# A transformer layer on eight cores: the first ternary operation shared between GpSimd and VectorE, and the first operands loaded in pieces of 512 tokens

## The chip, the cores and the metric

The kernel runs on all 8 cores of one Trainium2 chip. Each core computes one of the 8 sequences of the batch, so that the cores run the same program and exchange nothing. A core has five engines that matter here: TensorE (PE), VectorE (DVE), ScalarE (ACT), GpSimd (POOL) and SyncE (SP, which only issues transfers). The metric is the device time of the slowest core in microseconds.

## The reference, cut to what matters

```python
# L0_attn_x: (8, 2048, 1024); 16 heads of 64; grouped linear layers, 8 groups of 128
qkv = grouped_linear(x, w_qkv)                 # q scaled by 1/8
out = softmax(q @ k.T) @ v
x = layernorm(x + grouped_linear(out, w_proj, b_proj))

def weight_quant(w):                           # one scale for a whole matrix
    scale = 1.0 / clip(mean(abs(w)), 1e-05)
    return clip(round(w * scale), -1.0, 1.0) / scale
def act_quant(x):                              # one scale for a token
    scale = 127.0 / clip(max(abs(x), axis=-1), 1e-05)
    return clip(round(x * scale), -128.0, 127.0) / scale
def bitlinear(x, w): return act_quant(x) @ weight_quant(w).T

h = silu(bitlinear(x, w_gate)) * bitlinear(x, w_up)    # 1024 -> 4096
x = layernorm(x + bitlinear(h, w_down))                # 4096 -> 1024
```

## The kernel before, in words

Attention is cut into 16 pairs of two heads and 1024 queries (P = 0 to 15), each into two units of 512 queries, each unit into 16 steps of 128 keys: 512 steps. A step (`emit_st`, `emit_pv`) is two matmuls for scores, one exponential of 128x1024 on ACT, two matmuls for the denominators and two for the values. After 16 steps DVE normalizes the unit (`norm`: two transposes, a copy, a reciprocal) and POOL multiplies and stores it (AO). The first 256 steps also compute q, k and v of each pair (`qkv_unit`: matmuls on TensorE, a cast from PSUM on DVE); for the second 256 steps k, q and v are loaded back from HBM.

The three feed-forward matrices wg, wu and wd are numbered 0, 1, 2. Each is 32 tiles of 128x1024 float32 (0.5 MB). Since the scale needs the mean over the matrix, every tile is loaded twice or kept: first DVE sums its absolute values ("sum", `TENSOR_REDUCE asum`), later two operations make it ternary ("tern"). The first multiplies by the scale and rounds to int8 (tile G), the second limits to -1 and 1 and writes fp8 (tiles wgq, wuq, wdq). Before the change both are DVE's for matrices 0 and 1, and the first is ACT's for matrix 2. Loads go to 30 staging slots, 22 to 29 of which lie on the input of q, k and v and are free only when the first 256 steps are over.

What is issued when follows from a list (`order`) of sums, terns and casts of x, each with its slot, and from credit: `weight_step` takes the next entries of the list as long as the credit lasts, `att_weights` adds a pace for every step of attention, and `tick` adds 0.8 at each small piece of feed-forward work. The queues are in order, so an entry whose load is late holds whatever stands behind it on its engine. `load_more` issues the load for a slot when the slot's last use has been issued; loads keep the list's order.

In the second half of the kernel a sequence of blocks is issued, and the remaining 256 attention steps are spread over them: P t (projection, first layer norm and quantizing of token tile t), GU t (gate and up, 8 parts of 16 matmuls), X t (a load) and D t (down). GU t needs the quantized tile t of P t; D t needs all of wdq.

Of the kernel before, what the change touches and what calls it, by code (L numbers as in the profile page):

```python
# [101 lines left out]
def build():  # L102
# [147 lines left out]
    def wcols(g, n=1):  # L250
        return slice(384 * g, 384 * (g + n))

    for n, (g, s_, lo) in enumerate(((2, 6, 0), (0, 6, 384), (5, 7, 0))):
        t_w[g] = sp.dma(sem(f"w0{n}"), stage[s_][:, lo:lo + 384], wqkv_d[:, wcols(g)])
    first = ((2, 0), (0, 0), (5, 0), (2, 1), (0, 1), (5, 1))
    for n, (g, hf) in enumerate(first):
        t_xT[(g, hf)] = sp.dma(sem(f"x0{n}"), stage[n][:, :], xT_d[g][:, 1024 * hf:1024 * hf + 1024])
    for g, s_, lo in ((2, 6, 0), (0, 6, 384), (5, 7, 0)):
        t_w[g] = act.do(lambda e, g=g, s_=s_, lo=lo: e.copy(
            wqkv_sb[:, wcols(g)], stage[s_][:, lo:lo + 384]), t_w[g])  # L260
        stage_tok[s_] = t_w[g]
    t_first = t_xT[(5, 1)]

    def cast_x(n):
        g, hf = first[n]
        dst = xT_sb[:, g, 1024 * hf:1024 * hf + 1024]
        if n in (0, 3, 4):
            t_xT[(g, hf)] = act.do(lambda e: e.copy(dst, stage[n][:, :]), t_xT[(g, hf)])
        else:
            t_xT[(g, hf)] = dve.do(lambda e: e.tensor_copy(dst, stage[n][:, :]), t_xT[(g, hf)])  # L270
        stage_tok[n] = t_xT[(g, hf)]

    for n in range(3):
        cast_x(n)
    for g, n in ((3, 2), (6, 2), (1, 1)):
        t = pool.dma(sem(f"w1{g}"), wqkv_sb[:, wcols(g, n)], wqkv_d[:, wcols(g, n)], t_first)
        for k in range(n):
            t_w[g + k] = t
# [822 lines left out]
```

How the kernel before makes its waits and increments, by code:

```python
    def replay(self, e):  # L90
        for fn, a, b, n in self.ops:
            if fn is None:
                e.wait_ge(a, b)
                continue
            ins = fn(e)
            if a is not None:
                ins.wait_op(a[0].handle, a[1], "sem-ge")
            if b is not None:
                ins.then_inc(b, n)
```

## Time and profile before

| | before |
|---|---|
| median of 3 runs (lowest to highest) | 1289.11 us (1284.99 to 1289.66) |
| profiled execution: its time, span of the slowest core | 1290.59 us, 1289.0 us |
| spans of the eight cores | 1278.8 to 1289.0 us |
| busy: PE, DVE, ACT, POOL | 1149.7, 911.7, 616.9, 117.4 us |
| granted TensorE clock, mean of the cores | 0.966 to 0.970 |

Busy is the time in which an engine executes. Idle time of an engine is only a loss where the engine sets the pace: ACT through the first 256 attention steps (an exponential takes 1.02 us), TensorE after them. The profiled core is core 4, and times in the text are from the start of its span.

### The profile page before, as it was taken

The page shows a single profiled execution, that of the slowest core. Times are in us where ns is not written, and L with a number is a line of the kernel's source. Part 1 is how long each engine was busy: PE and PEld are TensorE (multiplying, and loading weights), DVE is VectorE, ACT ScalarE, POOL GpSimd, SP SyncE. Part 2 cuts the span into 40 slices and gives each one's busy share as a digit, 9 for nine tenths or more (in the row PEclk, how much of TensorE's full clock was granted, in tenths as well). Part 3 has the DMA queues.
Part 4 walks back from the last instruction along what each step waited for, and adds up shares of the span by engine and source line. Part 5 has one row for each costly group of instructions (what it writes and reads, how often), then busy time and mean ns, then how long its engine had stood idle before and what let it go on. Part 6 is the DMA issues. An engine that isn't in the chain of part 4 may idle for free.

```text
span 1289.0 us, 17877 instructions; the slowest of 8 cores (1278.8 to 1289.0 us)
## 1 busy us (share of the span) xinstructions
PE 1149.7 (89%) x6465; PEld 455.1 (35%) x6502; DVE 911.7 (71%) x1797; ACT 616.9 (48%) x679; POOL 117.4 (9%) x146
## 2 busy tenths in 40 slices
PE   3888998884898886599999999999999999999997
PEld 0333333321333222233333333333444444444443
DVE  4878889977899874474664547353789777977774
ACT  3798998884454487555555555554011111110110
POOL 1222112220001000010010001000000000000000
PEclk8999999997899898799999999999999999999999
DMA  8999934569799757242323223020523333233313
GB/s 237 307 326 316 325 102 158 176 195 318 239 250 226 208 138 241 90 92 65 92 70 78 86 39 117 5 70 1 145 89 81 89 82 99 72 89 66 82 34 82
DMA packets 129031, 179.74 MB, mean 139 GB/s; under 512 B 90033, under 2 KB 90801, under 8 KB 128946
## 3 DMA queue, kind: packets, MB, share of 16 engines
q1 hardware_dynamic: 120050, 149.52, 41.1%
q0 software_dynamic: 8896, 29.08, 7.4%
q8 instruction: 55, 0.90, 0.3%
q14 instruction: 30, 0.25, 0.1%
HBM read 127.41 MB, written 30.93 MB: 123 GB/s over the span
## 4 chain that ended last, share of the span: by engine, by line
PE 66%; DVE 13%; DMA 12%; ACT 5%; issue 4%; SPq 0%; POOL 0%; DVEq 0%; ACTq 0%; POOLq 0%
PE ps L802 32%; PE ps L897 16%; DMA stage<-wu 6%; PE ps L553 6%; PE ps L571 6%; PE ps L578 5%; ACT P L559 4%; DMA stage<-wd 3%; DVE asum L417 2%; DVE G L434 1%; ACT G L430 1%; DMA stage<-wg 1%; DMA stage<-xT 1%; DVE wgq L440 1%; DVE h L814 1%
## 5 line engine op out<-in xcount | busy, mean ns | idle before, releaser
L559 ACT ACTIVATE P<-ps 128x1024 bf16<-128x1024 f32 x512 | 492.5, 1021 | 236.6 <-PE ps L553 234.9
L808 ACT ACTIVATE T<-ps,tsc 128x512 f32<-128x512 f32 x128 | 88.0, 687 | 376.3 <-PE ps L802 330.5
L802 PE MATMUL ps<-wgq,xqT 128*128 128x512 fp8e4 x1024 | 249.2, 383 | 15.2 <-DVE hm L840 5.2
L802 PE MATMUL ps<-wuq,xqT 128*128 128x512 fp8e4 x1024 | 250.0, 384 | 8.7 <-DVE h L814 8.6
L897 PE MATMUL ps<-wdq,hqT 128*128 128x512 fp8e4 x1024 | 229.9, 380 | 1.3 <-DVE wdq L440 1.3
L571 PE MATMUL ps<-P,onesb 128*64 128x512 bf16 x1024 | 206.3, 399 | 14.2 <-DVE DT L594 14.2
L553 PE MATMUL ps<-Q,K 64*128 64x512 bf16 x1024 | 175.0, 389 | 44.1 <-ACT P L559 34.7
L578 PE MATMUL ps<-P,V 128*64 128x512 bf16 x1024 | 199.9, 386 | 0.9 <-DVE RC L598 0.5
L802 PEld LDWEIGHTS ps<-wuq,xqT 128*128 128x128 bf16 x1024 | 97.0, 99 | 142.0 <-issue 35.3
L802 PEld LDWEIGHTS ps<-wgq,xqT 128*128 128x128 bf16 x1024 | 95.8, 98 | 144.9 <-issue 39.9
L897 PEld LDWEIGHTS ps<-wdq,hqT 128*128 128x128 bf16 x1024 | 97.4, 98 | 129.8 <-issue 17.8
L417 DVE TENSOR_REDUCE asum<-stage 128x1 f32<-128x1024 f32 x96 | 115.0, 1208 | 21.0 <-DMA stage<-wu 15.1
L810 DVE SCALAR_TENSOR_TENSOR T<-T,ps 128x512 f32<-128x512 f32 x128 | 87.1, 680 | 58.2 <-ACT T L808 57.9
L814 DVE SCALAR_TENSOR_TENSOR h<-ps,csc,T 128x512 bf16<-128x512 f32 x128 | 95.5, 746 | 43.6 <-PE ps L802 38.7
L902 DVE SCALAR_TENSOR_TENSOR Y<-ps,sdc,Y 128x512 f32<-128x512 f32 x32 | 23.8, 747 | 117.7 <-PE ps L897 112.9
L571 PEld LDWEIGHTS ps<-P,onesb 128*64 128x64 bf16 x1024 | 58.2, 110 | 128.2 <-issue 104.1
L553 PEld LDWEIGHTS ps<-Q,K 64*128 64x128 bf16 x1024 | 42.3, 94 | 152.9 <-issue 147.7
L831 DVE TENSOR_REDUCE hm<-h 128x1 f32<-128x512 bf16 x128 | 85.1, 680 | 1.7
L611 POOL TENSOR_TENSOR AO<-U,RB 128x512 bf16<-128x512 f32 x28 | 37.2, 1327 | 439.2 <-DVE RB L600 438.9
L578 PEld LDWEIGHTS ps<-P,V 128*64 128x64 bf16 x1024 | 59.5, 112 | 30.8 <-issue 5.7
L434 DVE TENSOR_SCALAR G<-stage,wst 128x1024 int8<-128x1024 f32 x64 | 49.7, 776 | 13.4 <-DMA stage<-wu 9.8
L594 DVE STREAM_TRANSPOSE DT<-ps 128x512 f32<-128x512 f32 x32 | 22.8, 712 | 34.0 <-PE ps L571 33.7
(95 smaller groups left out, 703.1 us busy)
## 6 DMA issues: line engine op xcount, KB each, us to landing
stage<-wu SPq DMA_DIRECT2D x64, 512.0 KB, 12.2
stage<-wd SPq DMA_DIRECT2D x58, 512.0 KB, 5.5
stage<-wg SPq DMA_DIRECT2D x42, 512.0 KB, 19.1
stage<-xT SPq DMA_DIRECT2D x16, 512.0 KB, 13.6
XB<-x SPq DMA_DIRECT2D x16, 512.0 KB, 5.3
xp_s<-XB SPq DMA_DIRECT2D x16, 512.0 KB, 2.6
Y<-xp_s SPq DMA_DIRECT2D x16, 512.0 KB, 4.3
y<-Y SPq DMA_DIRECT2D x16, 512.0 KB, 2.6
```

The costliest lines, as they stand in the source:

```text
L417: t = dve.do(lambda e, w=w, k=k, src=src: e.tensor_reduce(asum[:, 32 * w + k:32 * w + k + 1], src[:, :], AX.X, ALU.add, apply_absolute_val ...
L434: t = dve.do(lambda e, w=w, src=src, b=b: e.tensor_scalar(G1[b][:, :], src[:, :], wst[:, 8 * w + 2:8 * w + 3], 1.0, ALU.mult, ALU.min), g1 ...
L553: t = pe.do(lambda e, lo=lo, h=h: e.matmul(bank(sb + h), K_sb[buf][lo:lo + 64, 128 * kc:128 * kc + 128], Q_sb[buf][lo:lo + 64, 512 * qc:51 ...
L559: exp_tok[i] = act.do(lambda e: e.activation(P_sb[i % 4][:, :], bank(sb, 2), AF.Exp, bias=-C0, scale=0.125), pv_tok.get(i - 4), t)
L571: t = pe.do(lambda e, h=h: e.matmul(ps[64 * h:64 * h + 64, 2560:3072], onesb[:, 64 * h:64 * h + 64], P_sb[i % 4][:, 512 * h:512 * h + 512] ...
L578: t = pe.do(lambda e, h=h: e.matmul(ps[64 * h:64 * h + 64, 2048:2560], V_sb[buf][:, kc, 64 * h:64 * h + 64], P_sb[i % 4][:, 512 * h:512 * ...
L802: tp = pe.do(lambda e, ic=ic, w=w, bk=bk: e.matmul(bank(bk), xqT[b][:, ic, :], W_sb[w][:, 8 * q + ic, sl], start=(ic == 0), stop=(ic == 7) ...
L808: ta = act.do(lambda e: e.activation(T[:, :], bank(gb), AF.Tanh, bias=0.0, scale=tsc[:, t:t + 1]), tp, T_free[k], sc_tok[t])
L810: tg = dve.do(lambda e: e.scalar_tensor_tensor(T[:, :], T[:, :], 1.0, bank(gb), ALU.add, ALU.mult), ta)
L814: th = dve.do(lambda e: e.scalar_tensor_tensor(h_sb[b][:, hs], bank(ub), csc[:, t:t + 1], T[:, :], ALU.mult, ALU.mult), tg, h_free[b], tp, ...
L831: hm_tok[t] = dve.do(lambda e: e.tensor_reduce(hm[:, 8 * (t % 2) + oc:8 * (t % 2) + oc + 1], h_sb[t % 2][:, 512 * oc:512 * oc + 512], AX.X ...
L897: tp = pe.do(lambda e, jc=jc, bk=bk, sl=sl: e.matmul(bank(bk), hqT[b][:, jc, :], W_sb[2][:, jc, sl], start=(jc == 0), stop=(jc == 31)), *p ...
```

## The change

It has six parts. (1) At the start, the weights of the first pair come in three transfers of 128 columns and its x in 12 pieces of 512 tokens, one of them on ACT's queue; DVE casts two pieces, GpSimd ten, and ACT's casts of x are gone. The bias transfer and its five operations on DVE now stand behind these. (2) Of every four first ternary operations of wg and wu three are GpSimd's and one DVE's, with four G tiles for two; for wd all are GpSimd's and ACT has none. (3) The second operation (`limit`) is issued two or three entries after the first. (4) The loads of wu go around a ring of 12 slots, not 8; the slots on the input of q, k and v are freed at step 230 and not at 256. (5) AT, the operand of the projection, has two buffers, loaded one tile further ahead, with one buffer RB in exchange. (6) The paces are 0.5 (first 40 steps), 0.57 and 0.6 for 0.55, 0.75 and 0.95; attention alone ends at step 252, not 256; and the ternary tiles of wd are all asked for at the first X block.

```diff
+    for n, (c, co) in enumerate(((8, 1024), (0, 0), (16, 2048))):
+        t_w[c] = act.dma(sem(f"w0{n}"), stage[6][:, 128 * n:128 * n + 128], wqkv_d[:, co:co + 128])
+    pieces = ((2, 0), (0, 0), (5, 0), (2, 1), (5, 1), (2, 2), (5, 2), (2, 3), (5, 3), (0, 1), (0, 2), (0, 3))
+    for n, (g, j) in enumerate(pieces):
+        t_x4[(g, j)] = (act if n == 1 else sp).dma(
+            sem(f"x0{n}"), stage[n // 2][:, 512 * (n % 2):512 * (n % 2) + 512],
+            xT_d[g][:, 512 * j:512 * j + 512])
...
+    def cast_x(n):
+        g, j = pieces[n]
+        q = dve if n < 2 else pool
+        stage_tok[n // 2] = t_x4[(g, j)] = q.do(lambda e: e.tensor_copy(
+            xT_sb[:, g, 512 * j:512 * j + 512],
+            stage[n // 2][:, 512 * (n % 2):512 * (n % 2) + 512]), t_x4[(g, j)])
...
-    order += [("tern", 1, k, k % 8, True) for k in range(16)]
-    order += [("tern", 0, k, k % 8, True) for k in range(22, 24)]
+    ring = list(range(8)) + [18, 19, 20, 21]
+    order += [("tern", 1, k, ring[k % 12], True) for k in range(16)]
+    order += [("tern", 0, 22, 4, True), ("tern", 0, 23, 5, True)]
...
-            if hold[0] and w == 2:
+            if hold[0] and s_ >= 22:
                 return
...
             if kind == "sum":
+                while second:
+                    yield limit()
...
-            if w == 2:
-                t = act.do(lambda e, w=w, src=src, b=b: e.activation(
-                    G1[b][:, :], src[:, :], AF.Identity, bias=0.0, scale=wst[:, 8 * w + 2:8 * w + 3]),
...
-            g1_tok[b] = dve.do(lambda e, w=w, k=k, b=b: e.tensor_scalar(
-                W_sb[w][:, k, :], G1[b][:, :], -1.0, 1.0, ALU.max, ALU.min, saturate=False), t, extra)
+            own = w < 2 and b == 3
+            t = (dve if own else pool).do(lambda e, w=w, src=src, b=b: e.tensor_scalar(
+                G1[b][:, :], src[:, :], wst[:, 8 * w + 2:8 * w + 3], 1.0, ALU.mult, ALU.mult),
+                g1_tok[b], t_stat[w], load_tok.get(o))
             used(o, t)
+            if own:
+                yield 0.8, None
+            second.append((w, k, b, t))
+            if len(second) > 2:
+                yield limit()
...
+    def limit():
+        w, k, b, t = second.popleft()
+        g1_tok[b] = dve.do(lambda e: e.tensor_scalar(
+            W_sb[w][:, k, :], G1[b][:, :], -1.0, 1.0, ALU.max, ALU.min, saturate=False),
+            t, t_qkv_last[0] if w == 2 else None)
+        t_tern[(w, k)] = g1_tok[b]
+        return 0.75, None
...
-            pace = 0.55 if 0 not in t_red else 0.75 if ast[0] < 230 else 0.95
+            pace = 0.5 if ast[0] < 40 else 0.57 if 0 not in t_red else 0.6
...
-    for i in range(0, 256, 2):
+    for i in range(0, 252, 2):
...
+        if i == 230:
+            hold[0] = False
+            for s_ in range(22, 30):
+                stage_tok[s_] = t_qkv_last[0]
+            load_more()
...
-            need_weights(2, 31)
+            if t == 0:
+                for k in range(32):
+                    need_weights(2, k)
```

Three places of the resulting order follow. The first is SP's queue at the start of the program; stage is the staging slot, bf the tile of the bias. Before:

```order
L82 DMA bf<-bproj 1x1024
L82 DMA stage_108<-wqkv 128x384 x2
L82 DMA stage_109<-wqkv 128x384
L82 DMA stage_102<-xT 128x1024
L82 DMA stage_103<-xT 128x1024
```

And of the change:

```order
L82 DMA stage_106<-xT 128x512 x2
L82 DMA stage_107<-xT 128x512 x2
L82 DMA stage_108<-xT 128x512 x2
L82 DMA stage_109<-xT 128x512 x2
L82 DMA bf<-bproj 1x1024
```

The bias transfer has moved from the head of the queue to behind eleven pieces of x (its first three pieces are left out here).

The second place is DVE's queue at the start, of the change; rows with bf are the bias, K and Q are the first keys and queries, which the first scores need, and asum is a sum.

```order
L253 CAST xT_sb<-stage_104 128x512 [waits x01]
L266 MEMSET b_63 128x1024
L268 CAST b_63<-bf 1x1024 [waits dve,bias0]
L269 TENSOR_TENSOR bf<-bf,b_63 1x1024 [waits dve]
L270 CAST bmid<-bf 1x1024 [waits dve]
L271 TENSOR_TENSOR bf<-bf,bmid 1x1024 [waits dve]
L272 CAST blo<-bf 1x1024 [waits dve]
L502 CAST K_47<-ps 128x512 [waits pe]
L508 CAST Q_51<-ps 128x512 [waits pe]
```

Before, the five bias operations stood ahead of the first cast of x; now they stand between it and the first keys.

The third place is DVE's queue at the first ternary tiles, at step 150 or so. Before:

```order
L434 TENSOR_SCALAR G_69<-stage_102,wst 128x1024
L440 TENSOR_SCALAR wgq<-G_69 128x1024 [waits dve]
L434 TENSOR_SCALAR G_70<-stage_103,wst 128x1024
L440 TENSOR_SCALAR wgq<-G_70 128x1024 [waits dve]
L482 CAST V_50<-ps 128x512 [waits pe]
```

And of the change:

```order
L450 TENSOR_SCALAR wgq<-G_70 128x1024 [waits pool]
L434 TENSOR_SCALAR G_73<-stage_107,wst 128x1024
L450 TENSOR_SCALAR wgq<-G_71 128x1024 [waits pool]
L502 CAST K_48<-ps 128x512 [waits pe]
L450 TENSOR_SCALAR wgq<-G_72 128x1024 [waits pool]
L493 CAST V_50<-ps 128x512 [waits pe]
L450 TENSOR_SCALAR wgq<-G_73 128x1024 [waits dve]
```

Three of four first operations have left this queue, and each second one that follows them waits for GpSimd.

## Rows read from the trace of the kernel before

**Rows 1.** ScalarE's timeline: start, duration, instruction, idle time before it and its releaser.
```profile
16.83 1.94 ACT L559 ACTIVATE P<-ps 128x1024 bf16<-128x1024 f32 x2 [5.88 <-PE ps L553]
...
36.44 1.94 ACT L559 ACTIVATE P<-ps 128x1024 bf16<-128x1024 f32 x2 [10.19 <-PE ps L553]
...
303.15 1.94 ACT L559 ACTIVATE P<-ps 128x1024 bf16<-128x1024 f32 x2 [15.10 <-PE ps L553]
```

**Rows 2.** VectorE's timeline, normalizations after steps 144, 224 and 240.
```profile
183.10 0.72 DVE L594 STREAM_TRANSPOSE DT<-ps 128x512 f32<-128x512 f32 x1 [0.69 <-PE ps L571]
...
270.18 0.70 DVE L594 STREAM_TRANSPOSE DT<-ps 128x512 f32<-128x512 f32 x1
...
298.68 0.71 DVE L594 STREAM_TRANSPOSE DT<-ps 128x512 f32<-128x512 f32 x1
```

**Rows 3.** Busy time by stretch, cut at normalizations and at first tanh of GU blocks.
```profile
core 4: us, PE busy (x) PEld busy (x) DVE busy (x) ACT busy (x) POOL busy (x), PEclk, DMA share, GB/s
183.10:270.20 87.10, 76.35 (x544) 28.43 (x550) 84.92 (x133) 77.61 (x81) 16.98 (x18) 1.00 0.45 137
332.90:381.80 48.90, 48.00 (x283) 17.90 (x283) 47.30 (x79) 28.40 (x32) 2.96 (x3) 1.00 0.92 268
381.80:444.60 62.80, 52.80 (x283) 18.74 (x283) 57.16 (x94) 28.42 (x33) 6.25 (x8) 0.92 0.83 222
444.60:550.20 105.60, 75.24 (x409) 26.98 (x410) 60.65 (x120) 71.26 (x74) 6.59 (x8) 0.89 0.58 160
550.20:624.30 74.10, 72.11 (x419) 26.68 (x420) 41.08 (x96) 40.05 (x44) 6.61 (x8) 1.00 0.29 72
```

**Rows 4.** VectorE's timeline: bias operations, and the last first-pair cast of x.
```profile
2.62 0.68 DVE L240 CAST b<-bf 1x1024 bf16<-1x1024 f32 x1 [0.36 <-DMA bf<-bproj]
...
6.55 0.68 DVE L244 CAST blo<-bf 1x1024 bf16<-1x1024 f32 x1
...
22.73 0.69 DVE L270 CAST xT_sb<-stage 128x1024 bf16<-128x1024 f32 x1 [3.64 <-DMA stage<-xT]
```

**Rows 5.** Groups by form, VectorE from 183 to 270 us: busy, mean ns.
```profile
L434 DVE TENSOR_SCALAR G<-stage,wst 128x1024 int8<-128x1024 f32 x38 | 29.2, 769 | 0.0
```

**Rows 6.** VectorE's timeline, one ternary tile after another.
```profile
245.50 0.69 DVE L440 TENSOR_SCALAR wuq<-G 128x1024 fp8e4<-128x1024 int8 x1
246.11 0.75 DVE L434 TENSOR_SCALAR G<-stage,wst 128x1024 int8<-128x1024 f32 x1
246.89 0.69 DVE L440 TENSOR_SCALAR wuq<-G 128x1024 fp8e4<-128x1024 int8 x1
```

**Rows 7.** Groups of GpSimd, 26 to 270 us: busy, mean ns, idle before.
```profile
L611 POOL TENSOR_TENSOR AO<-U,RB 128x512 bf16<-128x512 f32 x13 | 17.1, 1318 | 52.7 <-DVE RB L600 52.4 <-POOL xT_sb L412 0.2
...
L412 POOL CAST xT_sb<-stage 128x1024 bf16<-128x1024 f32 x10 | 10.5, 1046 | 19.2 <-DMA stage<-xT 19.1
```

**Rows 8.** Timeline of all engines, 254 to 257 us.
```profile
254.19 0.71 DVE L434 TENSOR_SCALAR G<-stage,wst 128x1024 int8<-128x1024 f32 x1
...
254.42 1.60 POOL L611 TENSOR_TENSOR AO<-U,RB 128x512 bf16<-128x512 f32 x1 [11.49 <-DVE RB L600]
...
254.93 1.64 DVE L440 TENSOR_SCALAR wuq<-G 128x1024 fp8e4<-128x1024 int8 x1
```

**Rows 9.** Timelines of VectorE and TensorE between the two halves.
```profile
307.05 0.68 DVE L730 TENSOR_TENSOR XB<-ps,XB 128x512 f32<-128x512 f32 x1
...
318.05 0.43 DVE L765 TENSOR_SCALAR XQ<-XQh 128x1024 bf16<-128x1024 f16 x1
...
325.84 0.58 PE L725 MATMUL ps<-wproj_sb,AT 128*128 128x128 bf16 x4 [9.01 <-DMA AT<-at_s]
```

**Rows 10.** VectorE's sums (L417) in the second GU block.
```profile
381.80:444.60 62.80, 26.29 (x22) 0.92 0.83 222
```

**Rows 11.** The staging tiles from 450 to 530 us: reloads of wd.
```profile
L82 SPq DMA_DIRECT2D stage<-wd x22: 327/328/337, 466.3 to 521.7; - x22
...
DMA to landing us min/median/max: 3.6/4.6/10.3
```

More of the change, by code:

```diff
@@ L145, in build @@
     AO7 = alloc("AO7", [128, 1024], BF16)[0]
-    AT = alloc("AT", [128, 8, 128], BF16)[0]
-    blo, _ = alloc("blo", [128, 1024], BF16, at=off[0] - 2048)
+    AT = [alloc(f"AT{i}", [128, 7, 128], BF16)[0] for i in range(2)]
+    blo, _ = alloc("blo", [128, 1024], BF16, at=off[0] - 3584)
     b3, _ = alloc("b3", [128, 1024], BF16)
@@ L157, in build @@
     XQh, _ = alloc("XQh", [128, 1024], FP16, at=XQo)
-    G1 = [alloc(f"G1{i}", [128, 1024], I8)[0] for i in range(2)]
+    G1 = [alloc(f"G1{i}", [128, 1024], I8)[0] for i in range(4)]
     xqT = []
@@ L189, in build @@
     U_sb = [alloc(f"U{i}", [128, 512], F32)[0] for i in range(2)]
-    RB = [alloc(f"RB{i}", [128, 512], F32)[0] for i in range(2)]
+    RB = alloc("RB", [128, 512], F32)[0]
     DT = alloc("DT", [128, 512], F32)[0]
@@ L248, in bias_rows @@
         return pool.dma(sem("bias1"), b3[2:3, :], blo[0:1, :])
[L250 to L278, printed above, removed]
     t_b3 = bias_rows()
@@ L310, in build @@
     order += [("tern", 1, k, k % 8, True) for k in range(24, 32)]
+    rest = [k for k in range(32) if not 8 <= k < 14]
     ring = [0, 1] + list(range(22, 30))
-    rest = [k for k in range(32) if not 8 <= k < 14]
     order += [("sum", 2, k, ring[n % 10], True) for n, k in enumerate(rest)]
@@ L328, in build @@
     t_red = {}
-    g1_tok = [None, None]
+    g1_tok = [None] * 4
     g1_n = [0]
@@ L473, in qkv_unit @@
         wt = wqkv_sb[:, g * 384 + co:g * 384 + co + 128]
-        pre = [t_w[g], t_xT[(g, j // 2)], *free[b]]
+        pre = [t_w[c], t_x4[(g, j)] if (g, j) in t_x4 else t_xT[(g, j // 2)], *free[b]]
         if what == "v":
@@ L921, in down @@
         bg.append((0.8, fin))
-    for u_ in (("k", 0), ("q", 0), ("v", 0)):
+    for u_ in (("k", 0), ("q", 0)):
         qkv_unit(0, *u_)
@@ L927, in build @@
     emit_st(1)
-    for u_ in (("k", 1), ("v", 1)):
+    for u_ in (("v", 0), ("k", 1)):
         qkv_unit(0, *u_)
-    for n in range(3, 6):
-        cast_x(n)
     load_more()
-    credit = [2.6]
-    units = deque([(0, "k", 2), (0, "v", 2), (0, "k", 3), (0, "v", 3), (0, "q", 1),
+    credit = [0.0]
+    units = deque([(0, "v", 1), (0, "k", 2), (0, "v", 2), (0, "k", 3), (0, "v", 3), (0, "q", 1),
                    (0, "q", 2), (0, "q", 3)])
@@ L956, in build @@
             bgstep(2.0)
-        for _ in range(2 if i < 8 else 1):
-            if units:
-                qkv_unit(*units.popleft())
+        if units:
+            qkv_unit(*units.popleft())
     assert not units
@@ L964, in build @@
         bgstep(1.0)
-    load_at(1)
-    hold[0] = False
-    for s_ in range(22, 30):
-        stage_tok[s_] = t_qkv_last[0]
-    load_more()
     gu_on[0] = True
@@ L1005, in need_weights @@
                 run_later(force=True)
+                while totals:
+                    totals.pop()(7)
+            assert not wdone[0] or (w, k) in t_tern
     for kind, t in seq:
@@ L1023, in build @@
                 load_tile(t + 1)
-                if t + 1 != 8:
-                    load_at(t + 1)
+                if t + 2 < 16 and (t + 2) // 8 == t // 8:
+                    load_at(t + 2)
         elif kind == "GU":
```

43 lines of the change are left out of this document (26 added, 17 removed).

## The prediction

> **What bounds the kernel now.** I read the share of busy time first and then, since the stages have different limits, the timeline of each engine that waits. Through the first 256 steps ScalarE should set the pace, one exponential of 1.02 us after another. It is interrupted in two places: 10.19 us at 36 us and 15.10 us at 303 us [rows 1], and both times TensorE had been held by VectorE. In front of the second, the normalization after step 240 stands at 298.68 us, 28.5 us behind the one before it [rows 2]; 16 steps normally need 87.1/5 = 17.4 us. VectorE was there in its queue at a ternary tile whose load was late. The reader should see in the stretch from 183 to 270 us that VectorE is busy for 84.92 of 87.10 us while ScalarE is at 77.61 [rows 3]: 80 steps take 1.09 us each, and VectorE is about as much the limit as ScalarE.
>
> In the second half TensorE should be the limit. An undisturbed GU block takes 48.9 us, and one with its D block 74.1 us; the second GU block takes 62.8 us, and the third with its D block 105.6 us, with TensorE busy for 75.24 us of it [rows 3]. So 13.9 + 31.5 = 45.4 us are lost there: first to the sums of wd, which fill VectorE, then to its ternary tiles, whose reloads hold ScalarE and VectorE.
>
> My sum is made against the profiled execution, 1290.6 us, which is 1.5 us above the median.
>
> **The start.** VectorE's five bias operations last from 2.62 to 7.23 us, 4.6 us [rows 4], and were hidden behind the first load. Now they wait for a transfer behind eleven pieces of x, and K and Q, so the first scores, stand behind them. The sixth half megabyte of x had landed by 22.7 us [rows 4]; eleven pieces are 2.9 MB, so my estimate for the bias is 16 to 20 us, for the first exponential 22 to 26 us instead of 16.83 [rows 1]: 5 to 9 us lost. In return all of the first pair's x is then cast by GpSimd, and the sums are issued more slowly, so the 10.19 us wait should go. Bounds are -9 and +10 us; I take a gain of 4 at step 144, the sums being bound by their loads.
>
> **Steps 144 to 240.** Before, a ternary tile costs VectorE 1.39 us, start to start: 0.61 from the second operation to the next first, 0.78 for the first [rows 6]. In 87.1 us 38 such pairs are 52.8 us [rows 5]; the other 34.3 us (casts, normalizations) are 0.43 us per step. After: credit of 4 x 0.75 + 0.8 = 3.8 at a pace of 0.6 gives four tiles in 6.33 steps, with 4 x 0.61 + 0.78 = 3.22 us of ternary work on VectorE and 2.72 us of the rest: 5.94 us, under the 6.58 us that 6.33 steps of 1.04 us take.
>
> GpSimd then has three operations. No row shows this one on GpSimd. The nearest is its cast of the same float32 tile, 1.05 us; from above I bound it by twice its two-input operation on half the size, 2 x 1.32 = 2.64 us [rows 7]. I take 1.05, since it reads one tile and writes fewer bytes than the cast.
>
> What these three cost VectorE also has two bounds. While GpSimd ran its 1.60 us operation, a 0.69 us limit of VectorE took 1.64 us and ended 0.55 us after it [rows 8], so they didn't run at once: nearly a whole limit was left over. If every GpSimd operation holds VectorE like that, three of them cost 3.15 us per four tiles; if VectorE always has other work meanwhile, nothing. The Trainium skill states such a rule in "SBUF — State Buffer", section "Who interferes with whom": GpSimd has only the port pair that VectorE's two-port modes also use, and whichever starts second waits for all of the other's instruction. The row above agrees, 1.64 us for 0.69; by this rule with nothing hidden the sum would be that of the first rival below.
>
> Casts from PSUM and normalizations, 2.72 us per four tiles, can hide most of the 3.15 us. Bounds are 0 and 3.15; I take 1.1, so 7.04 us per 6.33 steps, 1.11 us a step. GpSimd's queue also carries AO and the K, V and Q transfers, needed only a pair or more later. Six steps at 1.05 and 90 at 1.11 are 106.2 us; before, they took 298.68 - 183.10 = 115.6 us [rows 2]. Gain 9.4 us: the late-load wait goes, since the ring of 12 slots asks for its tiles some ten steps ahead.
>
> **Between the halves.** From 298.68 us to the first tanh at 332.90 us are 34.2 us [rows 2, 3]. Of them TensorE waited 9.01 us for AT [rows 9], which was loaded only behind the last AO; with two buffers it is issued at step 226. What stays is four steps (4.4 us), the chain on tile 0 from XB to the quantized XQ, 307.05 to 318.48 us, 11.4 us [rows 9], with about 10 us around it for projection, transpose and the first 8 to 16 matmuls: 26 us. Gain 8 us. But four attention steps are left over, at most 4 us. Bounds: a gain of 0 to 12.
>
> **GU blocks 0 to 2.** Sums take 26.29/22 = 1.2 us each [rows 10]. In the second block VectorE had 57.16 us of work and the block took 62.8, 5.6 more [rows 3]; its work without sums is 30.9 us. After: GU 0 has 26 sums, 31 us, and somewhat less other work, as no h is quantized yet; I take 59 us, 10 lost. GU 1 has 10 sums (12 us) and 14 limits at 0.69 us (9.7): 52.6, with 5.6 and 2 us of waiting for GpSimd's port 60 us, 11 lost. GU 2 has 18 limits, 43 us, less than TensorE's 48.9; but the last 12 tiles share three slots, and a reload lands in 4.6 us [rows 11]: with GpSimd's 1.05 us, 5.7/3 = 1.9 us a tile against about 1.5 issued: 5 us lost. That is 26 instead of 45.4 us: gain 19.4. ScalarE's 32 first operations cost nothing there, and give nothing beyond this. Bounds: 0 to 30.
>
> From the fourth GU block the work is the same, TensorE-bound; I cost it at nothing. Sum: 4 + 9.4 + 8 - 4 + 19.4 = 36.8 us, so 1290.6 - 36.8 = 1253.8 us, or **1252 us** beside the median.
>
> **Rivals.** *The port is fully exclusive in practice.* Then a step takes (5.94 + 3.15)/6.33 = 1.44 us, 30 us more over 90 steps, and the ternary tiles of wd, 32 x 1.05 = 34 us less what I already count, some 14 more: 1296 us. For it: the 1.64 us row [rows 8]. Against: that row met a queue with no cast next. The rule of the Trainium skill's "SBUF — State Buffer" speaks for this one.
>
> *GpSimd's operation is slow.* This is the one that makes it slower. At 2.64 us, four tiles occupy the port for 3 x 2.64 + 3.22 = 11.1 us, 1.76 us a step, 58 us more; wd's tiles at 2.64 + 0.61 take 104 us and hold VectorE for some 40 us more: 1350 us. At 1.6 us it would cost 14 us in the steps and 23 in wd, all of the gain: that is where it decides. For it: the AO row, 1318 ns for 512 [rows 7]; against: that one has two inputs. The Trainium skill's "GPSIMD Engine Reference", section 4.1, calls an operation with one input on GpSimd roughly line rate and one with two about twice as slow as VectorE; no row here shows it for this operation.
>
> *The start gives back what it is for.* The bias wait costs all of 9 us, loads bind up to step 100, and the chain XB to XQ eats the gain between the halves: 13 us and some 5 less, 1270 us. For it: the last x landed 3.64 us late even before [rows 4].
>
> *Better than costed.* GpSimd's work hides completely (6 us) and GU blocks 0 to 2 lose 10 instead of 26 us: 1230 us. The work that would hide it is there; that sums then find VectorE free is less sure.
>
> **Chances and range.** My forecast 0.43, better 0.22, the weak start 0.13, the port 0.12, slow GpSimd 0.10. Half a per cent (6.4 us) is about what a measurement of this kernel can tell from no change: faster means under 1282.7, slower over 1295.5. The first three and a tail of the port give faster 0.80; the port is split over same, 0.06, and slower, which with slow GpSimd is 0.14. The range leaves out slow GpSimd, part of the port and the lowest fifth of the better case: 1224 to 1290 us. The likeliest case by itself is 1240 to 1264.
>
> **What would show it.** Right: GpSimd's G at about 1.05 us; limits stretched to about 1.2 us on average; the normalization after step 240 at about 285 us; no wait for AT; the first tanh near 310 us; GU 2 with D 0 near 80 us. Wrong: G over 1.6 us; first exponential later than 26 us with waits still behind it; a step between 150 and 240 over 1.25 us; GpSimd idle for reloads of wd for more than 15 us in all with TensorE idle beside it.

## The result, and the profile after

The changed kernel takes 1274.4 us in the median beside 1287.9 us for the kernel before on the same chip, a ratio of 0.9892 with a 95% interval of 0.9879 to 0.9905: 13.5 us faster, where 36.8 us had been forecast. (Medians are over all executions; every ratio here leaves out those in which the clock of one die was lower, and without that one the changed kernel's median is 1273.9 us and the gain 13.9.) The profiled execution took 1273.9 us, with a span of 1272.2 us on core 7.

I laid the same marks over both traces: the normalizations after steps 144, 224 and 240, and the first tanh of each GU block. From VectorE's timeline after, the rows that answer to [rows 2]:

```profile
179.07 0.72 DVE L605 STREAM_TRANSPOSE DT<-ps 128x512 f32<-128x512 f32 x1 [0.69 <-PE ps L582]
...
275.59 0.70 DVE L605 STREAM_TRANSPOSE DT<-ps 128x512 f32<-128x512 f32 x1
...
296.28 0.71 DVE L605 STREAM_TRANSPOSE DT<-ps 128x512 f32<-128x512 f32 x1
```

And the windows of after, which answer to [rows 3]: steps 144 to 240, then GU 0, GU 1, GU 2 with D 0, and GU 3 with D 1.

```profile
179.10:296.30 117.20, 95.56 (x650) 33.51 (x648) 108.63 (x136) 94.10 (x99) 83.19 (x71) 0.96 0.72 226
332.30:384.00 51.70, 48.39 (x284) 17.93 (x283) 49.83 (x70) 28.45 (x33) 5.62 (x7) 1.00 0.67 201
384.00:448.60 64.60, 52.56 (x286) 18.66 (x285) 51.95 (x95) 28.58 (x33) 29.63 (x22) 0.92 0.79 201
448.60:537.70 89.10, 77.04 (x420) 27.27 (x419) 57.62 (x111) 40.11 (x44) 27.41 (x26) 0.94 0.53 143
537.70:609.40 71.70, 71.70 (x420) 26.68 (x419) 38.72 (x88) 40.26 (x45) 6.90 (x9) 1.00 0.32 76
```

Beside the marks of before, and with what the prediction had put in each place (us):

| | before | after | forecast change | change |
|---|---|---|---|---|
| to step 144 | 183.1 | 179.1 | -4 | -4.0 |
| steps 144 to 240 | 115.6 | 117.2 | -9.4 | +1.6 |
| to the first tanh | 34.2 | 36.0 | -8 + 4 | +1.8 |
| GU 0 | 48.9 | 51.7 | +10 | +2.8 |
| GU 1 | 62.8 | 64.6 | -3 | +1.8 |
| GU 2 with D 0 | 105.6 | 89.1 | -27 | -16.5 |
| from there to the end | 738.8 | 734.5 | 0 | -4.3 |
| span | 1289.0 | 1272.2 | | -16.8 |

(The +4 are the attention steps left over, for which the prediction named no place.) Three places thus have to be explained: 11 us in the steps, 6 us between the halves, 7.5 us in the three GU blocks (12 gained, 19.4 forecast).

The profiled core of before is the slowest of eight in the steps: over the cores of each execution steps 144 to 240 take 112.2 to 115.6 us before (median 113.8) and 117.2 to 120.6 after (median 117.2), so this stage lost rather 3.4 us than 1.6. Within it the first 80 steps went from 87.1 to 96.5 us and the last 16 from 28.5 to 20.7.

**The steps.** The groups of VectorE and GpSimd in steps 144 to 240 of after (busy time, mean ns of one, idle time before them):

```profile
L450 DVE TENSOR_SCALAR wgq<-G 128x1024 fp8e4<-128x1024 int8 x32 | 37.5, 1195 | 4.5 <-POOL G L434 4.5
L450 DVE TENSOR_SCALAR wuq<-G 128x1024 fp8e4<-128x1024 int8 x25 | 26.7, 1090 | 1.5 <-POOL G L434 1.5
L434 DVE TENSOR_SCALAR G<-stage,wst 128x1024 int8<-128x1024 f32 x15 | 14.4, 959 | 0.7 <-DMA stage<-wu 0.7
```

```profile
L434 POOL TENSOR_SCALAR G<-stage,wst 128x1024 int8<-128x1024 f32 x45 | 59.8, 1340 | 14.5 <-DVE wuq L450 6.0 <-DVE wgq L450 5.8 <-DVE wst L371 2.3
```

A limit, 0.69 us when nothing is in its way [rows 6], now averages 1.15 us over 57 of them, 26 us in all, and only 6 us of idle time before them wait for GpSimd's result. The instruction itself is stretched, and GpSimd's is too: at their fastest three in a row take 3.30 us, 1.10 each, and the mean is 1.34. The mean of the limits is a mixture. The shortest take 0.65 us, and the longest is this one, of VectorE, beside three operations of GpSimd:

```profile
207.85 3.30 POOL L434 TENSOR_SCALAR G<-stage,wst 128x1024 int8<-128x1024 f32 x3
209.01 2.69 DVE L450 TENSOR_SCALAR wgq<-G 128x1024 fp8e4<-128x1024 int8 x1 [1.51 <-POOL G L434]
```

It ended 0.55 us after GpSimd's third operation, as the limit of [rows 8] ended 0.55 us after GpSimd's.

**Between the halves.** From TensorE's timeline, and from the table of transfers from 290 to 325 us (KB each, median us from issue to landing):

```profile
326.94 1.86 PE L813 MATMUL ps<-wgq,xqT 128*128 128x512 fp8e4 x4 [14.59 <-DMA xqT<-XQ]
```

```profile
stage<-wd SPq DMA_DIRECT2D x11, 512.0 KB, 19.7
...
xqT<-XQ SPq DMA_TRANSPOSE x1, 9.0
```

SyncE's timeline, start and duration of the issuing:

```profile
292.10 14.06 SPq L82 DMA_DIRECT2D stage<-wd  x10
...
317.66 4.29 SPq L78 DMA_TRANSPOSE xqT<-XQ  x1
```

TensorE no longer waits for AT, as forecast, but 14.59 us for the transposed tile xqT. SyncE had issued ten loads of wd ahead of that transfer, because the held slots are now released at step 230.

**The GU blocks.** The rows of VectorE and GpSimd in GU 1 and GU 2 with D 0 (384 to 540 us):

```profile
L450 DVE TENSOR_SCALAR wdq<-G 128x1024 fp8e4<-128x1024 int8 x32 | 24.8, 786 | 13.5 <-POOL G L434 13.5
```

```profile
L434 POOL TENSOR_SCALAR G<-stage,wst 128x1024 int8<-128x1024 f32 x32 | 44.5, 1401 | 20.0 <-DMA stage<-wd 15.5 <-DVE wst L371 3.4 <-DVE XB L756 0.6
```

Read as a chain: the reload of a slot is late, GpSimd waits 15.5 us for it, VectorE's limit waits 13.5 us for GpSimd, and the quantization of h stands behind the limit. All these waits for reloads end in GU 2. TensorE's longest wait in GU 1, 5.69 us for an h at 401 us, has another beginning, a sum whose load was late:

```profile
395.11 1.22 DVE L420 TENSOR_REDUCE asum<-stage 128x1 f32<-128x1024 f32 x1 [3.63 <-DMA stage<-wd]
```

The counts suggest where the 12 us came from, and e11 tests it. The sums of wd (count in brackets) in GU 0 of before, and in GU 0 and GU 1 of after:

```profile
332.90:381.80 48.90, 10.79 (x9) 1.00 0.92 268
```

```profile
332.30:384.00 51.70, 26.38 (x22) 1.00 0.67 201
384.00:448.60 64.60, 9.61 (x8) 0.92 0.79 201
```

Of the 32 sums, before had 9 in GU 0 and 22 in GU 1 [rows 10]; after has 2 ahead of GU 0, 22 in it and 8 in GU 1, since all tiles of wg and wu are finished before GU 0 (before, 11 of their limits were in it).

### The profile page after: what moved, and what is told of

The parts are those of the page before. It is cut to its first block, busy times and chain, and to the rows that moved or that the text cites. A ratio compares the mean times of both kernels' runs of the same rounds, so it can differ in the third digit from the quotient of the medians.

```text
span 1272.2 us, 17965 instructions; the slowest of 8 cores (1261.5 to 1272.2 us)
## 1 busy us (share of the span) xinstructions
PE 1155.9 (91%) x6502; PEld 453.8 (36%) x6502; DVE 907.3 (71%) x1748; ACT 581.4 (46%) x644; POOL 232.1 (18%) x236
## 4 chain that ended last, share of the span: by engine, by line
PE 66%; DVE 16%; DMA 8%; issue 4%; POOL 3%; ACT 3%; SPq 0%; POOLq 0%; DVEq 0%; ACTq 0%
PE ps L813 31%; PE ps L908 16%; PE ps L564 6%; PE ps L582 6%; DMA stage<-wu 5%; PE ps L589 5%; ACT P L570 2%; POOL G L434 2%; DVE wgq L450 2%; DVE asum L420 2%; DVE wuq L450 1%; DMA stage<-wd 1%; DMA xqT<-XQ 1%; DVE G L434 1%; DVE h L825 1%
## 5 line engine op out<-in xcount | busy, mean ns | idle before, releaser
L813 PE MATMUL ps<-wgq,xqT 128*128 128x512 fp8e4 x1024 | 248.4, 382 | 26.8 <-DMA xqT<-XQ 17.5
L813 PE MATMUL ps<-wuq,xqT 128*128 128x512 fp8e4 x1024 | 251.7, 385 | 13.9 <-DVE h L825 13.9
L582 PE MATMUL ps<-P,onesb 128*64 128x512 bf16 x1024 | 206.5, 399 | 11.5 <-DVE DT L605 11.4
L908 PEld LDWEIGHTS ps<-wdq,hqT 128*128 128x128 bf16 x1024 | 97.6, 98 | 126.0 <-issue 12.8
L434 POOL TENSOR_SCALAR G<-stage,wst 128x1024 int8<-128x1024 f32 x80 | 108.2, 1362 | 37.5 <-DMA stage<-wd 15.5
L589 PEld LDWEIGHTS ps<-P,V 128*64 128x64 bf16 x1024 | 59.4, 111 | 30.8 <-issue 5.5
L82 POOL DMA_DIRECT2D AT<-at_s x16 | 9.7, 604 | 234.4 <-PE ps L736 199.8
```

Source lines behind the costliest of these rows:

```text
L434: t = (dve if own else pool).do(lambda e, w=w, src=src, b=b: e.tensor_scalar(G1[b][:, :], src[:, :], wst[:, 8 * w + 2:8 * w + 3], 1.0, ALU ...
L582: t = pe.do(lambda e, h=h: e.matmul(ps[64 * h:64 * h + 64, 2560:3072], onesb[:, 64 * h:64 * h + 64], P_sb[i % 4][:, 512 * h:512 * h + 512] ...
L589: t = pe.do(lambda e, h=h: e.matmul(ps[64 * h:64 * h + 64, 2048:2560], V_sb[buf][:, kc, 64 * h:64 * h + 64], P_sb[i % 4][:, 512 * h:512 * ...
L813: tp = pe.do(lambda e, ic=ic, w=w, bk=bk: e.matmul(bank(bk), xqT[b][:, ic, :], W_sb[w][:, 8 * q + ic, sl], start=(ic == 0), stop=(ic == 7) ...
L908: tp = pe.do(lambda e, jc=jc, bk=bk, sl=sl: e.matmul(bank(bk), hqT[b][:, jc, :], W_sb[2][:, jc, sl], start=(jc == 0), stop=(jc == 31)), *p ...
```

## The experiments

Each is the changed kernel with the edit shown, unless another base is named. All marks are those of the slowest core of its profiled execution; the eight cores of one execution can lie 4 us apart in a stretch (GU 2 with D 0 of after: 86.8 to 90.9 us), so small differences between two kernels are read with that in mind.

**e1, release of the slots where before had it.**

```diff
-        if i == 230:
-            hold[0] = False
-            ...
-            load_more()
 ...
+    hold[0] = False          # behind the loop over the steps
+    ...
+    load_more()
```

> The changed kernel, with the staging slots on the input of q, k and v freed behind the last background work of the first half, as in the kernel before, and not at step 230. My theory is that the transpose of the first quantized tile stands in the transfer queue behind ten loads of wd: in the changed kernel it lands 9.0 us after its issue where 3.1 us is the median, and TensorE waits for it. Then it should land in 3 to 4 us here, the time from the normalization after step 240 to the first tanh should fall from 36.0 us to 29 to 31 us, and the whole time by 3 to 6 us (the sums of wd may give part back, their loads being later). The rival is that the chain on VectorE is what is late: then the first tanh stays at 35 to 37 us behind that normalization and the time is the same or up to 5 us longer.

1268.4 us, ratio 0.9844 (0.9829 to 0.9859): 6 us faster than the changed kernel. From step 240 to the first tanh 29.4 us instead of 36.0; the steps (117.2) and the three GU blocks (205.7) are as after. The same table of transfers, for e1:

```profile
stage<-wd SPq DMA_DIRECT2D x10, 512.0 KB, 10.8
...
xqT<-XQ SPq DMA_TRANSPOSE x1, 3.3
```

The transposed tile lands in 3.3 us, 5.7 less, so the loads ahead of it were the wait. (The profiled core is the best of e1's eight here: in the median of eight, 36.0 us become 30.8.) The early release itself loses 6 us and gives the GU blocks nothing.

**e2, the bias in front again.** The seven bias lines go back ahead of the loads of x.

```diff
+    tb0 = sp.dma(sem("bias0"), bf[0:1, :], bproj_d[:, :])
+    ...
     for n, (c, co) in enumerate(((8, 1024), (0, 0), (16, 2048))):   # the loads follow
```

> The changed kernel, with the bias transfer and its five operations on VectorE at the head of their queues again. My theory is that the bias costs the start 6 us, and that the loads of the weights, which run at the full rate up to step 100, take this back: the first exponential should be at 16 to 19 us and not at 23 to 24 us, the first normalization at 35 to 38 us and not at 41.9 us, but the one after step 144 only 0 to 2 us earlier than 179.1 us, and the whole time within 3 us. The rival is that the loads have slack: then all later marks move by 5 to 6 us and the time falls by 5 to 6 us.

1276.2 us, ratio 0.9900 (0.9883 to 0.9916): no better than after. The first exponential is at 11.6 us instead of 24.0, earlier than the 16 to 19 that I had expected, and the normalization after step 144 at 179.5 instead of 179.1. The 12 us are gone by the first normalization, at 42.9 us instead of 41.9: VectorE's queue stands there at a sum of wu whose load is late, and ScalarE waits 9.96 us.

```profile
25.63 1.22 DVE L420 TENSOR_REDUCE asum<-stage 128x1 f32<-128x1024 f32 x1 [11.75 <-DMA stage<-wu]
```

So what binds there is a load and not the bias.

**e3, GpSimd on half of the columns.** Three of four tiles of wg and wu get their first operation on 512 of 1024 columns; the G tiles are set to 0 at the start, and half of these weights are left out.

```diff
+            cols = 512 if w < 2 and not own else 1024
-                G1[b][:, :], src[:, :], ...
+                G1[b][:, 0:cols], src[:, 0:cols], ...
```

> The changed kernel, in which GpSimd's first ternary operation for wg and wu works on 512 of the 1024 columns (the rest of the tile is left as it was, so part of these weights is left out); the number of instructions, the loads and VectorE's work are the same. My theory is that GpSimd's operations shut VectorE's limits out of a shared port: VectorE's limits should then take 0.8 to 0.9 us on average between steps 144 and 240 and not 1.15 us, and these 96 steps 105 to 110 us and not 117.2 us. The rivals are that late loads or VectorE's own work set this stage: then the steps take 114 to 118 us.

1267.9 us, ratio 0.9831 (0.9806 to 0.9857). Steps 144 to 224, VectorE's limits, in e3:

```profile
L453 DVE TENSOR_SCALAR wgq<-G 128x1024 fp8e4<-128x1024 int8 x24 | 19.6, 832 | 2.1 <-POOL G L437 2.1
L453 DVE TENSOR_SCALAR wuq<-G 128x1024 fp8e4<-128x1024 int8 x24 | 18.2, 779 | 1.6 <-POOL G L437 1.6
```

The limits, unchanged in width, fall from 1.12 to 0.81 us in these steps, and 80 steps from 96.5 to 87.3 us. (VectorE's own 12 first operations go the other way, from 0.83 to 1.10 us each, so 3 of the 15 us won come back.) But the last 16 take 27.0 us instead of 20.7, and 96 steps still take 114.3: the theory of the port holds for the limits, and its 105 to 110 us were missed. The windows of e3 (steps 144 to 224, 224 to 240), and in the second VectorE's first operation:

```profile
181.90:269.20 87.30, 78.23 (x553) 28.26 (x550) 79.04 (x119) 77.31 (x82) 52.34 (x55) 1.00 0.69 216
269.20:296.20 27.00, 14.14 (x98) 4.84 (x98) 12.35 (x19) 16.83 (x18) 11.79 (x17) 0.87 0.99 323
```

```profile
L437 DVE TENSOR_SCALAR G<-stage,wst 128x1024 int8<-128x1024 f32 x4 | 3.0, 751 | 14.0 <-DMA stage<-wu 8.7 <-DMA stage<-wg 5.3
```

VectorE is busy for 12.35 of 27.00 us there and waits 14.0 us for loads, with the transfer engines at 0.99. A second limit stands behind the first.

**e4, all first operations of wg and wu on VectorE.**

```diff
-            own = w < 2 and b == 3
+            own = w < 2
...
-            pace = ... else 0.6
+            pace = ... else 0.98
```

> The changed kernel, with all first ternary operations of wg and wu on VectorE again; the pace after the second mean is 0.98 instead of 0.6, so that every tile stands within 2 to 4 steps of where it stood. Theory: what moving three of four to GpSimd saves on VectorE (0.78 us each) is nearly all paid back as VectorE waiting for the port (30 us of stretched operations in the stage). Then VectorE's limits take 0.7 us each here, and the 96 steps 116 to 124 us beside 117.2 us. The first rival is that sharing is a loss: under 112 us. The second is that sharing is worth what it saves on paper: over 128 us. The part after the first half should not change by more than 3 us.

1281.5 us, ratio 0.9940 (0.9917 to 0.9963). The same 80 steps, in e4:

```profile
L434 DVE TENSOR_SCALAR G<-stage,wst 128x1024 int8<-128x1024 f32 x49 | 40.1, 821 | 0.0
L450 DVE TENSOR_SCALAR wgq<-G 128x1024 fp8e4<-128x1024 int8 x24 | 17.5, 727 | 0.0
```

Without GpSimd a limit takes 0.71 us, and 80 steps 98.5 us instead of 96.5, all 96 steps 118.0 instead of 117.2, in my theory's range. So the sharing is worth 2 us in 80 steps and 0.8 in 96: 37 operations (49 less 12) of 0.82 us leave VectorE, and most of those 30 us come back in 48 limits stretched by 0.41 us and 4 us of waiting for GpSimd. The other 5 us by which e4 is slower lie mostly between the halves, 39.7 us instead of 36.0, where I had expected no change over 3 us; why was not tried. With none of wg and wu shared the kernel is still 0.6% faster than before.

**e5, half loads.** Ternary tiles of wg and wu are loaded with 512 columns; the operations keep their width.

```diff
+            half = 512 if kind == "tern" and w < 2 else 1024
-            load_tok[o] = sp.dma(..., stage[s_][:, :], src, stage_tok[s_])
+            load_tok[o] = sp.dma(..., stage[s_][:, 0:half], src[:, 0:half], stage_tok[s_])
```

> The changed kernel, but each ternary tile of wg and wu is loaded with its first 512 columns only (256 KB instead of 512), while both operations still work on all 1024 columns (the other half of the tile is left over from an earlier load, so this kernel leaves out loading half of those weights again). Theory, loads are a second limit that binds only after step 224: VectorE and GpSimd still hold steps 144 to 224 at 96 to 97 us (limits at 1.15 us on average), but the last 16 steps before the normalization after step 240 take 17 to 19 us instead of 20.7, and the transfer of the transposed tile lands sooner, so from that normalization to the first tanh 30 to 33 us instead of 36.0; time 1266 to 1270 us. Rival, the port alone sets both: 96.5 and 20.7 us, time 1274. Rival, loads set all of it: steps 144 to 224 under 92 us.

1267.6 us, ratio 0.9829 (0.9801 to 0.9858). My theory missed the steps: 96.6 and 20.6 us, as after, which is the rival's value. In the changed kernel itself loads bind nothing before step 240. The gain is all between the halves (29.4 us). xqT lands in 5.9 us instead of 9.0, and the chain on VectorE from the first half of XB to XQ is shorter too. In after:

```profile
301.24 0.68 DVE L741 TENSOR_TENSOR XB<-ps,XB 128x512 f32<-128x512 f32 x1
304.27 0.69 DVE L450 TENSOR_SCALAR wuq<-G 128x1024 fp8e4<-128x1024 int8 x1 [2.35 <-POOL G L434]
...
307.18 0.75 DVE L434 TENSOR_SCALAR G<-stage,wst 128x1024 int8<-128x1024 f32 x1 [1.62 <-DMA stage<-wu]
...
317.05 0.43 DVE L776 TENSOR_SCALAR XQ<-XQh 128x1024 bf16<-128x1024 f16 x1
```

And in e5:

```profile
301.35 0.68 DVE L742 TENSOR_TENSOR XB<-ps,XB 128x512 f32<-128x512 f32 x1
302.37 0.69 DVE L451 TENSOR_SCALAR wuq<-G 128x1024 fp8e4<-128x1024 int8 x1 [0.34 <-POOL G L435]
...
313.62 0.43 DVE L777 TENSOR_SCALAR XQ<-XQh 128x1024 bf16<-128x1024 f16 x1
```

16.2 us became 12.7: with half loads the wait for a G of GpSimd is 0.34 us instead of 2.35, and the 1.62 us wait for a load of wu is gone.

**e6, both.** e3 and e5 in one kernel.

> Both halves at once: GpSimd's first operation on wg and wu tiles works on 512 of the 1024 columns, and those tiles are loaded with 512 columns (half of their weights is left out of the result). Theory, two limits one behind the other: with GpSimd's half width alone the 96 steps from step 144 to 240 took 114.2 us, since the last 16 took 27.0 us waiting for loads; with both off, 80 steps take 87 us and the last 16 about 18, so 104 to 107 us, the value that I had forecast for the whole kernel; first tanh near 317 to 322 us, time 1258 to 1264 us. Rival, something else than loads holds the last 16 steps (the attention chain itself, or the queue of SyncE): 113 to 117 us again, time 1267.

Ratio 0.9765 (0.9741 to 0.9788), from executions of 1256.6 and 1259.1 us. The windows of e6:

```profile
181.00:267.30 86.30, 75.16 (x541) 28.14 (x547) 79.85 (x118) 76.21 (x81) 53.17 (x55) 1.00 0.53 144
267.30:283.80 16.50, 14.59 (x103) 5.09 (x101) 13.96 (x17) 16.50 (x19) 13.40 (x17) 1.00 0.94 266
```

102.8 us for 96 steps, a little below the 104 to 107 that I had expected, and in the last 16 ScalarE is busy for all of 16.50 us. The normalization after step 240 is at 283.8 us, where I had forecast 285 for the whole kernel: both limits together are what I had missed there.

**e7, a slower credit for wd's tiles.** On e1.

```diff
-            credit[0] = min(credit[0] + 0.8, 2.0)
+            credit[0] = min(credit[0] + (0.5 if "d" in t_stat else 0.8), 2.0)
```

> The held slots are released where the kernel before did it (as in e1, 1268.4 us), and once the scale of wd is known its ternary tiles are issued at a credit of 0.5 instead of 0.8 per group of four matmuls. Theory, these tiles are issued faster than their slots are reloaded, so that GpSimd and behind it VectorE's queue wait for the load: at 0.5 a tile comes every 2.3 us, the 13.5 us that VectorE waits for GpSimd in the second and third GU block drop to under 5, and the two blocks (63.4 and, with the first D block, 90.6 us) take 6 to 12 us less in sum; time 1257 to 1263 us. Rival, the two blocks are bound by the sums and by the quantization of h, whose VectorE work stays the same: within 3 us of e1, 1266 to 1270 us. Rival, the slower tiles are late for the first D block: that block waits, time above 1270 us.

1261.9 us, ratio 0.9790 (0.9775 to 0.9806). GU 1 takes 60.0 us and GU 2 with D 0 85.4, 8.6 us less than in e1. The limits of wd in e7, 384 to 540 us:

```profile
L450 DVE TENSOR_SCALAR wdq<-G 128x1024 fp8e4<-128x1024 int8 x32 | 31.7, 1000 | 2.0 <-POOL G L434 2.0
```

VectorE's wait for GpSimd is down from 14.9 us in e1 to 2.0, so issuing the tiles faster than their slots are reloaded was a cost. Now the limits are stretched instead, 1.00 us on average for 0.79 after.

**e8, wd's first operation on ScalarE again.**

```diff
+            if w == 2:
+                t = act.do(lambda e, ...: e.activation(G1[b][:, :], src[:, :], AF.Identity, ...), ...)
+            else:
```

> One part undone: the first operation of the 32 tiles of wd goes back to ScalarE, the rest is as in the changed kernel. Theory, the gain of 12 us in the first three GU blocks (205.4 instead of 217.3 us) comes from GpSimd taking these operations out of the queue in which the tanh of the GU blocks stands: the blocks go back to 214 to 220 us, time 1283 to 1288 us. Rival, which is what my prediction's sum says, ScalarE's operations cost nothing there and the gain comes from a smoother order of sums and limits: 203 to 208 us, time 1272 to 1277 us. Third, GpSimd's port costs VectorE more there than ScalarE's wait cost before: faster than 1272 us.

1277.6 us, ratio 0.9921 (0.9905 to 0.9937). The three GU blocks take 209.5 us: neither the 214 to 220 of my theory nor the 203 to 208 of the rival. GpSimd there is worth 4 of the 12 us on the slowest cores, and 6 of 13 in the median of the eight cores of each execution; in the whole time it is 3 us. VectorE's rows in GU 1 and GU 2 of e8:

```profile
L455 DVE TENSOR_SCALAR wdq<-G 128x1024 fp8e4<-128x1024 int8 x32 | 21.8, 698 | 4.6 <-ACT G L435 4.4
L826 DVE SCALAR_TENSOR_TENSOR T<-T,ps 128x512 f32<-128x512 f32 x16 | 10.9, 684 | 26.0 <-ACT T L824 25.9
```

The limits are short again, 0.70 us; but ScalarE waits for the loads (12.0 us) with a tanh behind, and VectorE waits 25.9 us for tanh.

**e9 and e10, wd's first operation on ScalarE, or by turns on GpSimd and ScalarE, at e7's credit.** On e7, with e8's edit (`w == 2`), or with `w == 2 and b % 2`.

> As e7 (1261.9 us), but the first operation of wd's tiles on ScalarE, as in the kernel before. Theory, at the slower credit the loads are no longer late, so ScalarE's queue isn't held in front of a tanh as it was in e8 (tanh waited for by VectorE 25.9 us), and the limits are no longer stretched by GpSimd's port (1.00 us on average in e7): limits 0.70 us, the second and third GU block 54 to 58 and 78 to 83 us instead of 60.0 and 85.4; time 1252 to 1258 us. Rival, 32 operations of 1.15 us in front of the tanh delay it whether loads are late or not: the two blocks as in e7 or worse, 1262 to 1270 us.

> As e7, but the first operations of wd's tiles go by turns to GpSimd and ScalarE. If the port is what is left in e7 (limits 1.00 us instead of 0.70) and ScalarE's operations delay the tanh (rival of e9), this lies between and could be the best of the three: 1256 to 1260 us. If only one of the two costs anything, it lies halfway between e7 and e9, within 2 us of their mean.

e9: 1255.5 us, ratio 0.9740 (0.9726 to 0.9755); GU 1 61.9 us, GU 2 with D 0 80.4, against 54 to 58 and 78 to 83 expected. The time is in my theory's range, and GU 1 isn't: VectorE still waits 8.9 us for tanh there and in GU 2, so part of ScalarE's price stays. e10: 1252.5 us, ratio 0.9721 (0.9707 to 0.9736), the fastest of all kernels here, below the 1256 to 1260 that I had expected and below both e7 and e9, so that both costs exist. (Its lead on e9 is small: the intervals of the ratios overlap, and the three GU blocks take 188.3 us against 194.0.) The windows of e10, GU 0 to GU 2 with D 0:

```profile
327.40:379.10 51.70, 48.24 (x283) 17.93 (x283) 49.80 (x70) 28.42 (x32) 5.61 (x7) 1.00 0.91 279
379.10:435.00 55.90, 50.05 (x284) 18.48 (x284) 48.42 (x90) 35.45 (x39) 15.56 (x14) 0.97 0.81 224
435.00:515.70 80.70, 73.61 (x419) 26.95 (x419) 58.41 (x116) 49.15 (x54) 17.61 (x17) 0.98 0.60 163
```

188.3 us instead of 205.4, with limits of 0.81 us. The steps are as after (117.3 us).

**e11, less ternary work in the steps.**

```diff
-            pace = ... else 0.6
+            pace = ... else 0.48
```

> The changed kernel with one number changed: the credit per attention step once the sums of wu are done is 0.48 instead of 0.60, so fewer ternary tiles stand in steps 144 to 240, and about ten of them go over into the first GU block. Theory, the gain of the first three GU blocks comes from the sums of wd, 22 of which now lie in the first block, where they are nearly free (51.7 us instead of 48.9), because all tiles of wg and wu are done before it; with tiles left over the sums move back to the second block and wd's tiles to the third: steps 144 to 240 take 104 to 110 us instead of 117.2, and the three blocks 212 to 220 us instead of 205.4; time 1268 to 1278 us, within 6 us of the changed kernel. Rival, the first three blocks gain from something else (the order of loads, GpSimd): they stay at 203 to 208 us and the time falls to 1262 to 1267 us.

1276.2 us, ratio 0.9901 (0.9884 to 0.9917), as the theory has it (the steps, at 110.4 us, end just above its 104 to 110). The windows of e11, steps 144 to 240 and the three GU blocks:

```profile
178.50:288.90 110.40, 93.54 (x650) 33.08 (x648) 99.26 (x122) 93.90 (x99) 66.94 (x62) 0.98 0.60 188
321.70:376.40 54.70, 50.13 (x284) 18.18 (x283) 51.88 (x75) 28.43 (x32) 13.24 (x12) 0.97 0.82 257
376.40:440.90 64.50, 53.45 (x286) 18.72 (x285) 50.81 (x89) 28.54 (x32) 5.53 (x8) 0.92 0.61 185
440.90:541.60 100.70, 81.66 (x420) 27.93 (x419) 72.47 (x127) 40.06 (x44) 51.34 (x41) 0.90 0.59 163
```

The steps give 6.8 us, and the GU blocks take back 14.5 (219.9 us): 11 limits move into GU 0, 8 of its 22 sums leave it, and 31 of wd's 32 limits end up in GU 2, which is the shape of before.

## Why the prediction was wrong

The direction was right, and so was the start: bias at 16.4 us, first exponential at 24.0, a gain of 4.0 us at step 144. Its reason also held: the 10.19 us wait is gone, and e2 shows that a load binds there. The sum was 20 us too good against the profiled execution, in three terms.

**"Casts from PSUM and normalizations, 2.72 us per four tiles, can hide most of the 3.15 us. ... I take 1.1"**. This step failed. Measured as the prediction worked it, 1.22 us a step times 6.33 less 5.94 us is 1.8 us per four tiles, 0.7 more than taken, which over 96 steps is the 11 us. The prediction was at odds with itself here: its sign "limits stretched to about 1.2 us" came true (1.15), but four limits of 1.2 for 0.69 us are 2.0 us, not the 1.1 of its sum. That GpSimd's concurrent work stretches VectorE's limits is shown: 1.12 us in the steps with full width (1.15 over all 57), 0.81 with half (e3), 0.71 with none (e4). The rival "the port is fully exclusive" had 3.15 us and 1.44 us a step; the truth lies between, and nearer the forecast. The Trainium skill's rule in "SBUF — State Buffer", section "Who interferes with whom", is that the later of the two waits for all of the other's instruction. The trace agrees: the 2.69 us limit ended 0.55 us after GpSimd's third operation. What the prediction had wrong is the share hidden behind other work, under half, 1.35 of 3.15 us, not two thirds. GpSimd's operation itself was priced right: 1.10 us at its fastest for a forecast of 1.05; the 1.34 us mean looks like the same contention from the other side.

**"Gain 9.4 us: the late-load wait goes, since the ring of 12 slots asks for its tiles some ten steps ahead."** From step 144 to 240 VectorE's rows have 0.7 us of it left (before, 12.8 in the last 16 steps), but the loads stand right behind the port: with it eased, the last 16 steps stretch to 27.0 us (e3). Only without both (e6) does the stage take 102.8 us, for 106.2 forecast. The prediction had costed the loads of this stage at nothing, with the ring as its reason. The ring carries them through the steps only with the port in front: just behind step 240 the last tiles of wu are late again (the next term).

**"Between the halves ... 26 us."** It was 36.0. AT cost no wait, as forecast. One part is the transfer of xqT behind ten wd loads, 9.0 us to landing for 3.3 (e1); the prediction hadn't counted what is queued behind the loads of the early release. The other is the chain on VectorE. From the first half of XB to XQ it takes 16.2 us after and 12.7 before, where it began at this row:

```profile
305.79 0.68 DVE L730 TENSOR_TENSOR XB<-ps,XB 128x512 f32<-128x512 f32 x1
```

(The prediction's 11.4 us count from the second half, at 307.05 [rows 9].) e5 shows what the 3.5 us are, waits for loads of wu and for the G made from one: with half loads the chain takes 12.7 us again. My estimate with both removed is 36.0 - 5.7 - 3.5 = 26.8 us, close to the 26 forecast; no run had both.

**GU 0 to 2, "gain 19.4 us".** It was 12, from errors of both signs. GU 0 was far better than the 59 us forecast: with 22 sums instead of 9 sums and 11 limits it took only 2.8 us more than before. GU 1 and GU 2 with D 0 were 4.6 and 10 us worse. "A reload lands in 4.6 us", 5 us lost, was too little: the 22 reloads of after land in 5.6 us in the median, GpSimd waits 15.5 us for them, just over the 15 that the prediction had named as a sign of being wrong, and e7 gets 8.6 us back by asking more slowly. "ScalarE's 32 first operations cost nothing there, and give nothing" was off by 4 us (e8), and hides two costs of its own, a tanh behind a late load and a limit behind the port; e10 lowers both. What carries the gain is that no wg or wu tile is left for GU 0, so the sums go there (e11).

**After the fourth GU block**, costed at nothing: 4.3 us less, of which 2.4 in GU 3 with D 1. TensorE's waits there are 1.9 us before (1.4 of them for an h of VectorE) and none after. No experiment was made on it, and why h comes earlier stays open; all eleven kernels show the 71.6 or 71.7 us.

Of the rivals, the weak start's 1270 us is nearest to the time, in the main by luck: the start itself was as I had forecast it, and of its reasons the one that the chain XB to XQ eats the gain between the halves held in part (3.5 us). The measured time lies in the stated range of 1224 to 1290 us, outside the 1240 to 1264 of the likeliest case.

## What to carry to other kernels

When work goes from one engine to another, price what stays by a run with both engines busy: here 37 operations of 0.82 us left VectorE in 80 steps, and 2 us came of it. Before counting a removed wait as a gain, look for the next limit by its own rows (here transfer engines at 0.99 and a slot ring), and for each transfer issued earlier ask what short one now queues behind it. In a kernel with an order table, look at what a shorter stage lets move: the largest gain here came with 22 sums in a block that had room for them.

## What the hardware showed that I had not expected

A wait of TensorE costs more than its length. In GU 1 of after 286 matmuls are busy for 52.56 us at a mean granted clock of 0.92, in GU 0 284 for 48.39 us at 1.00 (windows above): of the 12.9 us between the two blocks, 4.2 are slower matmuls. From TensorE's timeline after, 400 to 403 us:

```profile
401.38 1.87 PE L813 MATMUL ps<-wuq,xqT 128*128 128x512 fp8e4 x4 [5.69 <-DVE h L825]
```

Four matmuls right behind a wait of 5.69 us take 1.87 us; four of the same kind take 1.03 us at 383.7 us, in the stretch without waits. The window from that wait's end has a granted clock of 0.50 (the last three numbers are clock, DMA share and GB/s):

```profile
401.38:405.40 4.02, 4.02 (x12) 1.11 (x12) 4.02 (x5) 0.00 (x0) 0.00 (x0) 0.50 1.02 269
```

So these ran at the lower of the two clocks, 1.2 instead of 2.4 GHz. The prediction had counted lost waits alone.

The transposing transfer took 9.0 us to land instead of 3.3 when ten plain loads of 512 KB stood ahead of it on SyncE's queue, and its issuing alone 4.29 us instead of 1.34.
